# An attention-and-experts kernel: first stage in units of 2, 2, 4, 4, 4 tiles, weights in a stream of their own, two heads masked by VectorE

## The chip, the cores and the metric

The kernel runs on one core of one Trainium2 chip. The metric is the device time of one execution in microseconds, in this document simply "us". PE is TensorE, DVE VectorE, ACT ScalarE, POOL GpSimd, SP SyncE (which only issues DMAs here).

## What is computed

Input x is 8 sequences of 256 tokens of 128 numbers: 2048 tokens, 16 tiles of 128 tokens. Four layers, each added to x after a layer norm:

```python
    x = x + _layernorm(_L0_attn_ref(_layernorm(x, axis=-1), L0_attn_gamma, L0_attn_beta, L0_attn_Wqkv, L0_attn_Wout), axis=-1)
    x = x + _layernorm(_L0_ffn_ref(_layernorm(x, axis=-1), L0_ffn_weight, L0_ffn_bias, L0_ffn_delta_w, L0_ffn_delta_act), axis=-1)
```

The first is linear attention with 16 heads of 8 and elu + 1 on queries and keys, the second a matmul with input and weight quantised to 4-bit floats; the third (`_L1_attn_ref`) is gated linear attention with 16 heads of 64, the fourth (`_L1_ffn_ref`) a layer of experts that are found by product keys.

The last one, for every token and each of 8 heads: scores s1 and s2 of 32 keys each, the 10 largest of the 32x32 sums s1 + s2, a softmax over these 10, and a weighted sum of the experts they name:

```python
vals, best = jax.lax.top_k(all_scores, TOPK)
scores = jax.nn.softmax(vals, axis=-1)
h = jnp.einsum('bsd,bshkd->bshk', x, w_down)
h = jax.nn.gelu(h, approximate=False) * scores
out = jnp.einsum('bshk,bshkd->bsd', h, w_up)
```

## The kernel before

**Stages.** The work is cut into streams. The *front* (layers 1 and 2, up to the normed and transposed input `a2T` of layer 3) takes 4 tiles at a time, so there are 4 fronts. It uses the PSUM banks 3 and 4 for everything, and most of its DVE instructions go over 128x512 elements. The gated attention works on units of 2 tiles (one sequence), 8 units: *gla* (projections, gates, states; all its matmuls go through the one bank 0, one after the other), *mix* (four groups of scores, outputs and mean squares, banks 1 and 2 in turn, then `w_o`), and *tail* (the two layer norms after it). The expert layer works by tiles, k = 0 to 15: ACT copies the key scores of tile k out of bank 7 (L484), DVE finds the 10th largest sum per head (`choosing`, 8 steps choose0 to choose7, first line L725), POOL builds the 32x32 grid of sums of each head (`grids`, L372), ACT masks it (`cuts`, L502: Prelu with a steep slope sends all below the 10th to a huge negative number) and takes its exponential (`probabilities`, L511), PE transposes and adds up the 8 heads in banks 5 and 6 (L1164), DVE multiplies by the GELU of the down projection (`product`, L793), PE applies `w_up` (L1139), and DVE and POOL finish with a layer norm. The GELUs (`hidden`, L472) come four per unit of two tiles; before the first of the four a table of functions is loaded, and after the last one the program loads the table of Exp and Ln again (L475).

**What sets the order.** Every engine runs its instructions in order. Within an engine a step of a stream is the piece between two `yield`s, and the order in which the streams take turns is written out by hand as a string of letters per engine (`TURNS`): F front, G gla, M mix, T tail, C choosing, P cuts, X probabilities, H hidden, A grids, N last norm or outputs, Q queries, B the bank-7 work of PE. `side_by_side` first starts each stream up to its first `yield`, then each letter moves its stream on by one step.

**In the first front** the preparation of weights stands in line: ACT does Tanh of the deltas and a table load ahead of all else, POOL does `tweak` to a power and 13 steps of masks after its first rstd, DVE quantises the FFN weight (12 instructions) between `ln0c` and `q0`, and clears `k_bd` and `v_bd` (L908, L909) between `masked` and `attn`; ACT scales `w_q` and `w_o` (L460, L462) and copies the transposed FFN weight. Each layer norm of a front goes through POOL for the power -1/2 (L395: 128x8 for the first, 128x4 for the others), while DVE centres the input (L840), and then scales it (L844).

**carry()** (L642) writes one element by a DVE memset of its own in front of a series of instructions; it stands at 184 places.

## Time and profile before

| | us |
|---|---|
| median of 3 runs | 602.87 (598.86 to 602.91) |
| the profiled execution | 605.8 |
| its span, first to last instruction | 604.1 |

The span leaves 1.7 us outside. The mean granted clock of PE is 0.929 of full speed. A row of "windows" gives, for a stretch of the span, the busy time of each engine in it, with the number of instructions. Four stretches are used all through: until ACT takes the scores of tile 0 (start to 145.2 us), from there to those of tile 7 (361.1), to those of tile 15 (562.9), and to the end. "Idle before" in a row of lines is the time for which the engine stood still directly ahead of this instruction, with what ended it.

### The profile page before, as it was taken

The page shows a single profiled execution, that of the slowest core. Times are in us where ns is not written, and L with a number is a line of the kernel's source. Part 1 is how long each engine was busy: PE and PEld are TensorE (multiplying, and loading weights), DVE is VectorE, ACT ScalarE, POOL GpSimd, SP SyncE. Part 2 cuts the span into 40 slices and gives each one's busy share as a digit, 9 for nine tenths or more (in the row PEclk, how much of TensorE's full clock was granted, in tenths as well). Part 3 has the DMA queues.
Part 4 walks back from the last instruction along what each step waited for, and adds up shares of the span by engine and source line. Part 5 has one row for each costly group of instructions (what it writes and reads, how often), then busy time and mean ns, then how long its engine had stood idle before and what let it go on. Part 6 is the DMA issues. An engine that isn't in the chain of part 4 may idle for free.

```text
span 604.1 us, 8713 instructions
## 1 busy us (share of the span) xinstructions
PE 489.9 (81%) x2825; PEld 398.4 (66%) x2825; DVE 422.0 (70%) x1804; ACT 457.8 (76%) x606; POOL 349.1 (58%) x267
## 2 busy tenths in 40 slices
PE   2512877979699899999999999999899988667684
PEld 1411454767487678778777877788688867656674
DVE  5576358898679888889699887757776855754621
ACT  2300422626897999888699999999999999897893
POOL 4011201324843776566676973974987699396580
PEclk9955588999989999999999999999999999778789
DMA  6100000000000000000000000000000000000000
GB/s 205 25 17 0 1 0 18 2 0 2 0 1 1 2 2 0 2 1 10 0 2 8 4 0 10 0 2 2 10 1 1 2 10 0 2 9 1 1 10 9
DMA packets 8126, 5.57 MB, mean 9 GB/s; under 512 B 1665, under 2 KB 7698, under 8 KB 8082
## 3 DMA queue, kind: packets, MB, share of 16 engines
q1 hardware_dynamic: 8082, 5.03, 2.9%
q8 instruction: 22, 0.36, 0.2%
q14 instruction: 22, 0.18, 0.1%
HBM read 3.98 MB, written 1.05 MB: 8 GB/s over the span
## 4 chain that ended last, share of the span: by engine, by line
ACT 31%; DVE 26%; PE 23%; issue 13%; POOL 5%; DMA 1%; SPq 1%; POOLq 0%; DVEq 0%; ACTq 0%
ACT grid L511 9%; ACT grid L502 9%; PE ps L1164 3%; POOL grid L372 3%; PE ps L1273 3%; DVE cand_rest L747 2%; PE ps L1109 2%; DVE top L742 2%; ACT rms L617 2%; DVE top L752 2%; ACT gl L472 2%; ACT L472 1%; DVE hT L793 1%; PE ps L1139 1%; PE ps L1332 1%
## 5 line engine op out<-in xcount | busy, mean ns | idle before, releaser
L372 POOL TENSOR_TENSOR grid<-scores 128x1024 f32<-128x1024 f32 x128 | 242.4, 1915 | 25.8 <-PE ps L1164 25.8
L502 ACT ACTIVATE grid<-grid,neg_last 128x1024 f32<-128x1024 f32 x128 | 142.3, 1138 | 2.4 <-DVE last_log L764 2.0
L1164 PE MATMUL ps<-ident,grid 128*128 128x128 f32 x1024 | 132.3, 279 | 14.5 <-ACT grid L511 10.2
L511 ACT ACTIVATE grid<-grid,last_log 128x1024 f32<-128x1024 f32 x128 | 141.9, 1137 | 0.3
L1164 PEld LDWEIGHTS ps<-ident,grid 128*128 128x128 f32 x1024 | 120.3, 145 | 28.9 <-ACT grid L511 18.2
L395 POOL TENSOR_TENSOR rstd<-var_eps,neg_half 128x4 f32<-128x4 f32 (+1 forms) x20 | 27.3, 1366 | 98.2 <-DVE var_eps L823 84.9
L427 POOL TENSOR_TENSOR qs<-qs,rms 128x512 f32<-128x512 f32 x32 | 40.9, 1279 | 29.0 <-ACT rms L620 29.0
L1109 PE MATMUL ps<-a3T,w_downT 128*128 128x256 f32 x128 | 36.3, 408 | 11.7 <-ACT gl L472 10.2
L1139 PE MATMUL ps<-w_up,hT 128*128 128x128 f32 x256 | 37.2, 307 | 8.6 <-issue 5.3
L1139 PEld LDWEIGHTS ps<-w_up,hT 128*128 128x128 f32 x256 | 35.4, 220 | 11.1 <-issue 6.0
L725 DVE MAX8 best<-scores 128x8 f32<-128x32 f32 x256 | 25.3, 177 | 24.4 <-issue 24.4
L1273 PE MATMUL ps<-a2T,w_q 128*128 128x256 f32 x128 | 36.3, 408 | 5.2 <-DVE qs L987 3.2
L1323 PE MATMUL ps<-att,v_bd 128*128 128x256 f32 x128 | 37.4, 395 | 2.9 <-issue 2.3
L1332 PE MATMUL ps<-sq,half_mean 128*128 128x512 f32 x64 | 33.9, 612 | 5.2 <-DVE qs L1029 5.1
L1109 PEld LDWEIGHTS ps<-a3T,w_downT 128*128 128x128 f32 x128 | 22.7, 195 | 19.9 <-ACT gl L472 14.6
L1313 PE MATMUL ps<-qs,k_bd 128*128 128x256 f32 x128 | 33.7, 385 | 2.0 <-DVE x L1042 1.2
L1273 PEld LDWEIGHTS ps<-a2T,w_q 128*128 128x128 f32 x128 | 23.6, 198 | 14.7 <-DVE qs L987 7.0
L1355 PE MATMUL ps<-w_o,qs 128*128 128x128 f32 x256 | 31.5, 277 | 1.4 <-POOL qs L427 1.4
L793 DVE TENSOR_TENSOR hT<-ps,gl 128x1024 f32<-128x1024 f32 x16 | 19.5, 1218 | 17.6 <-PE ps L1164 17.6
L1355 PEld LDWEIGHTS ps<-w_o,qs 128*128 128x128 f32 x256 | 29.9, 192 | 2.8 <-POOL qs L427 2.7
L987 DVE SCALAR_TENSOR_TENSOR qs<-ps,shrink 128x512 f32<-128x512 f32 x32 | 21.8, 682 | 12.9 <-PE ps L1273 12.7
L1029 DVE TENSOR_SCALAR qs<-ps 128x512 f32<-128x512 f32 x32 | 21.9, 685 | 12.4 <-ACT sq L611 12.2
(200 smaller groups left out, 975.0 us busy)
## 6 DMA issues: line engine op xcount, KB each, us to landing
xin<-in_L_attn_x SPq DMA_DIRECT2D x4, 256.0 KB, 2.8
out<-x SPq DMA_DIRECT2D x8, 128.0 KB, 1.8
qs<-in_L_attn_Wq SPq DMA_DIRECT2D x1, 512.0 KB
qs<-in_L_attn_Wo SPq DMA_DIRECT2D x1, 512.0 KB
w_downT<-in_L_ffn_W_down SPq DMA_DIRECT2D x1, 512.0 KB, 4.5
w_up<-in_L_ffn_W_up SPq DMA_DIRECT2D x1, 512.0 KB, 5.8
w_qkv<-in_L_attn_Wqkv SPq DMA_DIRECT2D x1, 192.0 KB, 2.7
w_k<-in_L_attn_Wk SPq DMA_DIRECT2D x1, 128.0 KB
```

The lines of the kernel that those rows point to most:

```text
L372: pool.tensor_tensor(grid[:, n % GB, :, :], s[:, 2 * h, :].unsqueeze(2).broadcast_to([P, NS, NS]), s[:, 2 * h + 1, :].unsqueeze(1).broadca ...
L427: pool.tensor_tensor(chunks, chunks, rms[:, g % 2, :].rearrange("p (c r i) -> p c r i", c=2, r=GRP), ALU.mult).then_inc(S["o_used"], 1)
L502: nc.scalar.activation(g, g, ACT.Prelu, bias=neg_last[:, k % SLOTS, h:h + 1], alpha=STEEP).then_inc(X["cut_done"], 1)
L511: nc.scalar.activation(g, g, ACT.Exp, bias=last_log[:, k % SLOTS, h:h + 1])\
L1109: last = mm(ps[:, 7, n * UT:(n + 1) * UT], w_downT[:, 2 * i + n, :], a3T[:, :], start=True, stop=True)
L1139: last = mm(ps[:, 7, 0:P], hT[:, c, :], w_up[:, c, :], start=(c == 0), stop=(c == EC - 1))
L1164: last = mm(ps[:, 5 + c // 4, (c % 4) * P:(c % 4 + 1) * P], w[:, c * P:(c + 1) * P], ident[:, :], is_transpose=True, start=(h == 0 and c % ...
L1273: last = mm(ps[:, 0, r * UT:(r + 1) * UT], w_q[:, n // 2, n % 2 * 2 + r, :], hidden, start=True, stop=True)
L1313: last = mm(ps[:, 1 + g % 2, k * 256:(k + 1) * 256], k_bd[:, b, q, 2 * c + k, :], qs[:, b, q, :, cols], start=True, stop=True)
L1323: last = mm(dst, v_bd[:, b, q, n, :], att[:, g % 2, k, :, :].rearrange("p r i -> p (r i)"), start=True, stop=(n == 0))
L1332: mm(ps[:, 1 + g % 2, :], half_mean[:, :], sq[:, g % 2, :], start=True, stop=True)\
L1355: last = mm(ps[:, 1, t * P:(t + 1) * P], o_n[:, b, n // GRP, n % GRP, t * P:(t + 1) * P], w_o[:, n // GRP, n % GRP, :], start=(n == 0), st ...
```

## The change

- The front works on units of 2, 2, 4, 4 and 4 tiles: five fronts. The first two read and write half as many columns per instruction. One sequence is a gla unit, so the first two fronts feed units 0 and 1, each later one two units. The two `masked` instructions of a front become one.
- The preparation of the weights is a stream W with steps of its own on POOL (3), ACT (3), DVE (12) and PE (1), placed by the turn strings. `k_bd` and `v_bd` are cleared by POOL; the quantised weight has tiles of its own and its transpose goes through bank 7.
- The first gla unit takes the banks 0 and 6 in turn, the first mix unit the banks 1, 2, 5 and 7.
- From tile 6 on, heads 3 and 7 (20 grids of 128) are not masked by ACT. ACT takes the exponential of the whole grid into PSUM (`powers`, banks 3 and 4, free after the last front), and DVE writes (grid >= 10th largest) * power into the grid (stream E, `masks`). There is one `powers`, so ACT waits for the mask before it writes the next. DVE also makes `last` and `log_whole`, one small instruction each for each of these ten tiles.
- `carry()` is left out at all places but the one ahead of the 8 MATCH_REPLACE of a tile.
- All four turn strings are new.

```diff
-FRONTS = N_TOK // FUT
+FRONT_TILES = 2, 2, 4, 4, 4
+FRONTS = len(FRONT_TILES)
...
+FIRST_SHARED = 6
+DVE_HEADS = (3, 7)
+
+
+def by_dve(n):
+    return n // HX >= FIRST_SHARED and n % HX in DVE_HEADS
+
+
+def share(n, dve):
+
+    return sum(by_dve(m) == dve for m in range(n))
...
-             ACT="FFFFFFFFGGFGFFGFFGGMGGMMGMMGMFMMGGFGMGMGMCMMFGMHMHCFMCHPHXFCPGPPGFXXPXFPPMXPCGXXMXMCGPPMCGPMPXPGMXMX"
-                 "XPPPXCCMPXXFXGPXXGPHPPHXHMPHXCMMFGMPGFMXGPXCGCMXXMPPPXXMFXFCGPXGPFPXPPXXXCFCHHPHMPHXCGPMXGMXPPXPGMMC"
-                 "PCMGXXXMPXCPPPPXMPXPXPXXGFXGCXCHPHPPHPHPMXCMFXXGMPGXPMPGXXCMCGPXMXMXCPPXPXXMPPGXCPXXCHGPPHPHPPHXGCXX"
-                 "GXMXGPPPXGMXMCPCXXPPPMXMCPPXXMXMPXPXMGXPXCPCGXHPHPPHPHXMPCXPXMPMXXCXPXCXPXPMMXPMCPMXPMPXXXPPCXCXHPHP"
-                 "PHPHPPCPPXXXXXCXCXPPPCPXXPXXPPXXCXXCHPPHPHPHPPCXXXXXXPCPXCPXPXPPXPPXPXPXXPXXX",
...
+             ACT="FFWFFFWWFFGGFGFFFGFGGMMMFMMFMMGGFMGFFGFFGCGHHMHHCMCCMPPXMMPPXMMXFPPXMXPXCPXCXFPGXPGGFPGXFCFXPFXPPXXP"
+                 "PCFXGXHGHCHPPPGHMGCPMMGXXMGMXFPPMMXXMXPPXCXCPGXPGFXPXPFXGPPXMCMGMXGMMPFCXPCMHMHHGMFFPPPXHXCXPPPGFGXX"
+                 "PPXMXCXXMCGGMPPPGMMPXGXCMXMPPXPXXPMFXXCCHPPHXHGPGHXFXCXGMPPPMXMGXXMGXMCGCMPPMPCXXXPMPXPXXCXXCHGPGHPP"
+                 "HHCXGPPMGXXXPMXCMGXCXXPGMMCPPPXXPMMXXXXHPHGMGCCXXHPPHPCPXMPXXXPMMXXXCCMXPMPXPCXXPXMMXPPXMCXCHPHHPPHC"
+                 "XXPXXPXXXCPXCXPCPPXXXPXPXPXCXXCHPHPHPPHCXXXXXPCXCPPPPXXXXXXPPPXXXX",
...
+             DVE="FFFFFFFWWWWWFWWFWWWWWFFFFFFFFFFFFFFFFFFFFFFFFFFFFFFFFGFFGGGGGFGFGFMFFFMFFFFMFFFFFFFFFMMFFFFMFMFFFMFF"
+                 "FFGFTFGTTGTFTGTQGQGFCFCGCGMCFMFCFCFMCFFFFCCMFMFFFFFMMFCFFCCMFFCFFCFCFTCTTTTFTFNFQFGQFGFFGCCFCGNCFCGN"
...
+def first_tile(f):
+    return sum(FRONT_TILES[:f])
+
+
+def front_of(u):
+
+    f = max(f for f in range(FRONTS) if first_tile(f) <= u * T)
+    return f, u * T - first_tile(f)
...
+def gla_bank(u, i):
+
+    return 6 if u == 0 and i % 2 else 0
+
+
+def mix_bank(u, g):
+    return (1, 2, 5, 7)[g] if u == 0 else 1 + g % 2
...
+        powers = ps[:, 3:5, :].rearrange("p b n -> p (b n)")
...
-            sp.dma_start(xin[:, 0, :, :], x_dram[0]).then_inc(L["x_in0"], 16)
+            sp.dma_start(xin[:, 0, 0:FRONT_TILES[0], :], x_dram[:, 0:FRONT_TILES[0], :]).then_inc(L["x_in0"], 16)
...
-            def setup():
-
+            def weights():
+                yield 0, "pow"
                 pool.wait_ge(C["first"], 4)
-
                 pool.wait_ge(C["tweaked"], 2)
                 pool.tensor_tensor(tweak[:, :], twos[:, :], tweak[:, :], ALU.pow).then_inc(C["pow_done"], 1)
-                for t, v in ((tri, 1.0), (head_mask, 1.0), (rms_eps, RMS_EPS), (den_eps, DENOM_EPS),
+                yield 0, "masks"
+                for t, v in ((head_mask, 1.0), (den_eps, DENOM_EPS), (tri, 1.0), (rms_eps, RMS_EPS),
...
+                pool.wait_ge(C["setup_step"], SETUP_STEPS)
+                yield 0, "zero"
+                pool.memset(k_bd[:, :, :, :, :], 0.0).then_inc(C["k_zero"], 1)
+                pool.memset(v_bd[:, :, :, :, :], 0.0).then_inc(C["v_zero"], 1)
...
-            act.wait_ge(L["ld_ffn"], 64)
-            nc.scalar.activation(tweak[:, :], deltas[:, :], ACT.Tanh, scale=4.0).then_inc(C["tweaked"], 1)
-            act.wait_ge(C["tweaked"], 1)
-            nc.scalar.activation(tweak[:, :], tweak[:, :], ACT.Copy, scale=0.5).then_inc(C["tweaked"], 1)
-            nc.scalar.preload_act_table_set(EXP_LN)
-
-            def setup():
+            def weights():
+                yield 0, "tanh"
+                act.wait_ge(L["ld_ffn"], 64)
+                nc.scalar.activation(tweak[:, :], deltas[:, :], ACT.Tanh, scale=4.0).then_inc(C["tweaked"], 1)
+                act.wait_ge(C["tweaked"], 1)
+                nc.scalar.activation(tweak[:, :], tweak[:, :], ACT.Copy, scale=0.5).then_inc(C["tweaked"], 1)
+                nc.scalar.preload_act_table_set(EXP_LN)
+                yield 0, "scaled"
                 act.wait_ge(L["ld_gla"], 16 * 9)
-
                 nc.scalar.activation(w_q[:, :, :, :].rearrange("p q r v -> p (q r v)"), w_q_raw, ACT.Copy,
                                      scale=HD ** -0.5).then_inc(C["scaled_w"], 1)
                 nc.scalar.activation(w_o[:, :, :, :].rearrange("p q r n -> p (q r n)"), w_o_raw, ACT.Copy,
                                      scale=g_norm[:, 0:1]).then_inc(C["scaled_w"], 1)
+                yield 0, "wT"
                 act.wait_ge(C["wT_in"], 1)
-                nc.scalar.activation(ffn_wT[:, :], ps[:, 4, 0:P], ACT.Copy).then_inc(C["wT_out"], 1)
+                nc.scalar.activation(ffn_wT[:, :], ps[:, 7, 0:P], ACT.Copy).then_inc(C["wT_out"], 1)
...
+                    if by_dve(n):
+                        continue
...
-                    act.wait_ge(X["cut_done"], n + 1)
+                    if by_dve(n):
+                        i = share(n, True)
+
+                        if i:
+                            act.wait_ge(X["masked"], i)
+                        else:
+                            act.wait_ge(S["a2T_sb"], FRONTS)
+                        act.wait_ge(X["log_whole"], k - FIRST_SHARED + 1)
+                        act.wait_ge(X["grid_done"], n + 1)
+                        nc.scalar.activation(powers, g, ACT.Exp, bias=log_whole[:, k % SLOTS, h:h + 1])\
+                            .then_inc(X["power_done"], 1)
+                        continue
+                    act.wait_ge(X["cut_done"], share(n, False) + 1)
...
-                nc.scalar.activation(aT[:, :], ps[:, 3, :], ACT.Identity, scale=gamma[:, 0:1],
+                nc.scalar.activation(aT[:, 0:n_tok], ps[:, 3, 0:n_tok], ACT.Identity, scale=gamma[:, 0:1],
...
+            def weights():
                 steps = Steps(dve, C["wq_step"], 0, 11)
+                yield 0, "w0"
                 dve.wait_ge(C["pow_done"], 1)
-                for _ in quantise(ffn_w[:, :].rearrange("p (n k) -> p n k", k=BLK), quantised_w, mag_w, mag_w, quantised_w,
-                                  w_amax[:, :], w_pow2[:, :], tweak[:, 0:NBLK], lambda: dve.wait_ge(C["wq_step"], steps.n), steps.did, C["ready"]):
-                    pass
+                for n in quantise(ffn_w[:, :].rearrange("p (n k) -> p n k", k=BLK), quantised_w[:, :, :],
+                                  mag_w[:, :, :], mag_w[:, :, :], quantised_w[:, :, :], w_amax[:, :], w_pow2[:, :],
+                                  w_scale[:, :], w_inv[:, :], tweak[:, 0:NBLK], steps.need, steps.did, C["ready"]):
+                    yield 0, f"w{n}"
...
-                        carry()
...
+                        if k >= FIRST_SHARED:
+                            V.tensor_reduce(last[:, k % SLOTS, :], tp[:, :, TOPK:TOPK + 1], axis=AX.X, op=ALU.max)\
+                                .then_inc(X["lasts"], 1)
...
+                        if k >= FIRST_SHARED:
+                            V.scalar_tensor_tensor(log_whole[:, k % SLOTS, :], log_norm[:, :], -1.0, tp[:, :, 0],
+                                                   ALU.mult, ALU.subtract).then_inc(X["log_whole"], 1)
...
+            def masks():
+                for i, n in enumerate(n for n in range(TILES * HX) if by_dve(n)):
+                    k, h = n // HX, n % HX
+                    yield k, f"mask{h}"
+                    dve.wait_ge(X["power_done"], i + 1)
+                    dve.wait_ge(X["lasts"], k - FIRST_SHARED + 1)
+                    V.scalar_tensor_tensor(flat(grid[:, n % GB, :, :]), flat(grid[:, n % GB, :, :]),
+                                           last[:, k % SLOTS, h:h + 1], powers, ALU.is_ge, ALU.mult)\
+                        .then_inc(X["masked"], 1)
...
-                for b in range(NSEQ):
-                    V.tensor_tensor(kv0[:, b, :, :], ps[:, 3, b * 256:(b + 1) * 256].rearrange("p (k e) -> p k e", k=2),
-                                    head_mask[:, :].unsqueeze(1).broadcast_to([P, 2, P]),
-                                    ALU.mult).then_inc(S["kv_masked"], 1)
-                if setup:
-                    V.memset(k_bd[:, :, :, :, :], 0.0).then_inc(C["zeroed"], 1)
-                    V.memset(v_bd[:, :, :, :, :], 0.0).then_inc(C["zeroed"], 1)
+                V.tensor_tensor(kv0[:, 0:ft // 2, :, :].rearrange("p b k e -> p (b k) e"),
+                                low.rearrange("p (n e) -> p n e", e=P),
+                                head_mask[:, :].unsqueeze(1).broadcast_to([P, ft, P]),
+                                ALU.mult).then_inc(S["kv_masked"], 1)
...
-                    pe.wait_ge(X["prob_done"], n + 1)
+                    if by_dve(n):
+                        pe.wait_ge(X["masked"], share(n, True) + 1)
+                    else:
+                        pe.wait_ge(X["prob_done"], share(n, False) + 1)
...
+                def bank_free(i):
+
+                    sharing = i - 2 if u == 0 else i - 1
+                    if sharing >= 0:
+                        after(*used[sharing])
+                    return gla_bank(u, i)
...
-                    if g >= 2:
+                    if u and g >= 2:
```

## Rows read from the trace of the kernel before

**Rows 1.** The page, busy time of the engines over the whole span.
```profile
PE 489.9 (81%) x2825; PEld 398.4 (66%) x2825; DVE 422.0 (70%) x1804; ACT 457.8 (76%) x606; POOL 349.1 (58%) x267
```

**Rows 2.** Windows by stage: from:to, length, busy by engine, PE clock, DMA share, GB/s.
```profile
0.00:145.20 145.20, 88.20 (x354) 62.94 (x355) 95.59 (x286) 41.81 (x77) 30.32 (x45) 0.82 0.10 28
145.20:361.10 215.90, 199.09 (x1191) 162.72 (x1190) 181.55 (x790) 194.18 (x259) 146.16 (x104) 0.99 0.01 2
361.10:562.90 201.80, 176.26 (x1098) 148.60 (x1098) 129.93 (x650) 191.72 (x241) 151.32 (x104) 0.95 0.01 4
562.90:604.10 41.20, 26.35 (x184) 24.17 (x184) 14.96 (x80) 30.08 (x32) 21.32 (x16) 0.88 0.02 7
```

**Rows 3.** Windows of the first front and after it, columns as in rows 2.
```profile
0.00:33.00 33.00, 14.76 (x47) 10.80 (x47) 16.38 (x44) 8.92 (x12) 6.68 (x24) 0.97 0.37 105
33.00:61.20 28.20, 3.41 (x14) 2.50 (x12) 20.04 (x70) 0.88 (x2) 4.79 (x4) 0.50 0.03 9
61.20:145.20 84.00, 70.03 (x295) 49.65 (x296) 59.17 (x175) 32.02 (x63) 18.85 (x17) 0.88 0.01 4
```

**Rows 4.** Timeline of the first front: start, length, engine, line, idle before.
```profile
5.41 2.02 POOL L395 TENSOR_TENSOR rstd<-var_eps,neg_half 128x8 f32<-128x8 f32 x1 [3.54 <-DVE var_eps L836]
...
11.09 0.78 ACT L521 ACTIVATE aT<-ps,beta,gamma 128x512 f32<-128x512 f32 x1
...
14.76 0.69 DVE L887 TENSOR_SCALAR fqT<-ps 128x512 f32<-128x512 f32 x1
27.07 1.76 DVE L909 MEMSET v_bd<- 128x2048 f32 x1 [0.38 <-issue]
33.05 0.70 DVE L920 TENSOR_TENSOR ps<-ps,a 128x512 f32<-128x512 f32 x1 [2.17 <-PE ps L1215]
...
62.46 0.60 ACT L551 ACTIVATE a2T<-ps 128x512 f32<-128x512 f32 x1 [12.01 <-PE ps L1171]
```

**Rows 5.** Lines by form, DVE and POOL: busy us, mean ns, idle before.
```profile
L840 DVE TENSOR_TENSOR ps<-ps,mv 128x512 f32<-128x512 f32 x8 | 5.5, 689 | 0.0
L840 DVE TENSOR_TENSOR ps<-ps,gla_mv 128x256 f32<-128x256 f32 x8 | 3.4, 423 | 0.0
L793 DVE TENSOR_TENSOR hT<-ps,gl 128x1024 f32<-128x1024 f32 x16 | 19.5, 1218 | 17.6 <-PE ps L1164 17.6
L642 DVE MEMSET carrier<- 1x1 f32 x184 | 10.9, 59 | 2.3 <-DMA xin<-in_L_attn_x 1.9
L395 POOL TENSOR_TENSOR rstd<-var_eps,neg_half 128x4 f32<-128x4 f32 x16 | 19.2, 1203 | 84.9 <-DVE var_eps L823 84.9
L433 POOL TENSOR_TENSOR gla_rstd<-gla_var,neg_half 128x2 f32<-128x2 f32 x16 | 11.4, 710 | 26.0 <-DVE gla_var L823 25.8
```

**Rows 6.** Lines by form, ACT, columns as in rows 5.
```profile
L502 ACT ACTIVATE grid<-grid,neg_last 128x1024 f32<-128x1024 f32 x128 | 142.3, 1138 | 2.4 <-DVE last_log L764 2.0 <-POOL grid L372 0.2
L472 ACT ACT_TABLE_LOAD x10 | 12.8, 1283 | 0.2
```

**Rows 7.** Timeline of ACT around one table load, columns as in rows 4.
```profile
151.64 0.63 ACT L620 ACTIVATE rms<-rms 128x512 f32<-128x512 f32 x1
152.28 1.28 ACT L472 ACT_TABLE_LOAD   x1
153.58 0.60 ACT L472 ACTIVATE gl<-ps 128x512 f32<-128x512 f32 x1
```

**Rows 8.** Two DVE lines by source: duration ns min/median/max.
```profile
L764 DVE SCALAR_TENSOR_TENSOR last_log<-log_norm,top_d x16: 154/174/1755, 165.0 to 575.2; 128x8 f32<-128x8 f32 x16
...
L1003 DVE SCALAR_TENSOR_TENSOR kv_add<-kv_add,ref_step,ps x32: 346/348/349, 94.9 to 466.8; 128x128 f32<-128x128 f32 x32
```

**Rows 9.** Waits: who waited for whom, total us, times, longest.
```profile
POOL grid L372 <- PE ps L1164: 25.8, 12, 8.3
DVE best L725 <- issue: 24.4, 10, 11.3
```

**Rows 10.** Windows, columns as in rows 2.
```profile
200.00:320.00 120.00, 113.34 (x701) 93.55 (x700) 101.56 (x440) 108.19 (x147) 82.39 (x58) 1.00 0.01 2
```

294 lines of the change are left out of this document (147 added, 147 removed).

## The prediction

> **What bounds the kernel now.** I read the page first [rows 1]: no engine is full over the whole span, PE and ACT are the busiest, so the limit must change from stage to stage. I therefore cut the span at three marks that stand in both orders, ACT's copy of the key scores of tile 0, 7 and 15 [rows 2]. The reader sees four regimes. In stage 1 (145.2 us) every engine idles: ACT works 42 us of it, PE 88, DVE 96. In stage 2 (215.9) PE is busy 92%, ACT 90%, DVE 84%, all three near full. In stage 3 (201.8) ACT is alone: 95%, with PE at 87% and DVE at 64%. Stage 4 (41.2) is the rest of the last tiles. Then the timeline of the first front [rows 3, 4]: until `a2T` is copied at 62.5 nothing of the gated attention can start, and this is a chain in which DVE, PE, ACT and POOL wait for each other; from 33 us on PE does 3.4 us of work in 28.
>
> The sum is made against the profiled execution, 605.8 us (span 604.1). The median of the runs is 602.87, 2.9 less.
>
> **Stage 1, the first front.** A DVE instruction of 128x512 takes 0.69 us, one of 128x256 0.42 [rows 5], so each on the chain gives 0.27. Up to the arrival of the attention output (33.05) eight of them, 2.2; PE's 14.8 us in that stretch [rows 3] halve, and I take 6.4 of the 7.4 as on the path, since the key projection lies beside the ELU of q; five ACT instructions 1.0; POOL's power falls from 2.02 [rows 4] to the 1.20 of four columns [rows 5], 0.8; fewer statistics 0.5. The stream W takes things off the path: ACT's xnT came 1.6 us after its matmuls because of the table load ahead of it (no idle ahead of 11.09 [rows 4]; nrm was there at 8.2 and its transposes take 1.1), the quantiser kept DVE until 14.76, 0.8 after the matmul of q (11.92 + 2.07), and the clear of `v_bd` kept DVE until 28.8, 0.7 after the denominators [rows 4]. The memsets cost POOL about as much (3.6 us), between ln3b and ln4b, where it waits for the DVE's quantiser. But W also adds: ACT now does Tanh, a copy and a table load of 1.28 between exp(q) and exp(k), and DVE's w0 to w4, ahead of phik, wait for POOL's power: 2.2 on the path. The masks on POOL (3 us) end then just when `masked` wants them. Sum 2.2+6.4+1.0+0.8+0.5+1.6+0.8+0.7-2.2 = 11.8. From 33 to 61: 16 DVE instructions 4.3, statistics and aggregates 2.5, PE 1.7, ACT 0.2, four powers from 1.20 to 0.71 [rows 5] less what the centring hides 1.6, carries 0.3: 10.6. `a2T` comes at 40, 22.4 earlier.
>
> **Stage 1, from a2T to the scores of tile 0.** Before: 84.0 us, DVE 59.2 busy in it, 70% [rows 3]. Counting the DVE letters up to the first C: before, the second front (4 tiles), 4 steps of the third, 17 steps of gla, 13 of mix, 6 of tail; after, a front of 2 tiles, 10 steps of the third front, 14 of gla, 8 of mix, 6 of tail. A four-tile front costs DVE 29 us (the 36.4 until 61.2 less weights 3.8 and memsets 3.5), a two-tile one 29*0.42/0.69 = 17.7, ten steps 9.4. So fronts fall from 32.5 to 27.1, gla by 3 steps of 1 us, mix by 5 of 0.69: 59.2-11.8 = 47.4 us. At 70% this is 68 us; bounds: 84 (nothing is gained but the shift) and 56 (at the 85% of rows 10). Extra banks for unit 0 help it to the middle; I take 70. The mark comes at 110: **-35**, between -21 and -49.
>
> **Stage 2.** The work that left stage 1 comes back. DVE: before 30 steps of the third front and the fourth, 54.5 us; after, 24 steps and two whole fronts, 77.6; plus 3 of gla, 3 of mix, less one tile's output, +24; carries off, at most 70*0.06 [rows 5], of which I count 3 less what is hidden, 2: 181.6 to about 205. PE: 3.2 tiles of front more (18.2 us for four tiles in rows 3, at the granted 0.50 for a good part, so half of it warm, 2.3 a tile) and 5 of gla and mix: 199 to 211. ACT: 10 more. At the shares of before (DVE 84%, PE 92%) this is 245 or 229. DVE has shown 85% over 120 us [rows 10], and its share was set partly by PE; I take 236: **+20**, between +13 and +29.
>
> **Stage 3.** ACT's order has 65 cuts and 63 exponentials here before, 49 and 61 after: 18 instructions that follow each other at 1.04 (1.138 each, overlapping by 0.1 [rows 6]), -18.8. The new order is worse in one thing. Between the first and the last GELU of a unit, each step that needs Exp or Ln makes a table load, and one to come back. Before there are two such windows, seven loads beyond the 16 of the GELUs (two of the ten on L472, five elsewhere [rows 6]). Written out, the new string has them in units 1, 2, 3 and 5: 2+4+2+5 = 13. Six more, one in stage 2 and five in stage 3. A switch costs 1.30 from the end of the Exp to the start of the GELU [rows 7], so +6.5. ACT 191.7-18.8+6.5+0.6 = 180; at 95%, 189.5. DVE gets 16 masks at the price of L793, which also reads 1024 elements from PSUM and as many from SBUF (1.218 [rows 5]), 19.5, and two small ones per tile; `log_whole` is L764's twin, 0.17 in the median and 1.76 at worst [rows 8], so 0.3 to 1.9 a tile. DVE 130 to about 153, 81%: it holds. PE 177 of 190 would be 93%, as in stage 2, POOL 151, 80%. I take 191: **-11**, between 0 (PE stays at 87%) and -12. The first mask must follow the last front's `a2T`; it does in ACT's order.
>
> The Trainium skill ("ScalarE: Activation LUTs", What ACT_TABLE_LOAD costs) says a switch costs 1283 ns plus a drain of about 1380, 2.66 us. The trace shows the 1283, and 0.02 between it and its neighbours [rows 7]; by the page's figure the six switches would cost 16 instead of 8, and the sum would come out 8 us higher. I go by the row.
>
> **Stage 4.** Three cuts and one exponential fewer, 4 us of ACT's 30; POOL with 21 in 41 doesn't bound it. **-4**, between 0 and -5.
>
> Sum: -35+20-11-4 = -30. 605.8-30 = 575.8; I predict **576**.
>
> **The rivals.** (A) The forecast, 58%; its own range is 563 to 590.
> (B) DVE becomes the bound, 19%. It goes from 422 to about 445 us of work in a shorter time, in order, and all of it that is late delays PE's banks. For it: 84 to 85% wherever it is pressed [rows 2, 10]. Against it: 64% in stage 3. Stage 2 then takes 245 (+29), stage 1 gives 30, stage 3 gives 3 and the end 2: 600; about half of this case lies below 596.8.
> (C) The orders fit better than the shares of before, 15%. Stage 2 grows only by PE's bound of +13, stage 1 gives 42: -44, 562. For it: a busy PE isn't at its peak, and 25.8 us of POOL's idleness is waiting for PE [rows 9], which would shrink with it.
> (D) Slower: the hand-over, 8%. ACT may write `powers` only after DVE has done the mask before, and DVE's mask stands in its queue behind waits of its own, the longest of which is 11.3 us for scores [rows 9]. Behind ACT stand all other cuts, behind PE's transposes the banks. With 20 masks it eats the whole gain at 30/20 = 1.5 us each, and is slower by over 1% from 1.8; at 2.2 the time is 620. Against it: two masks a tile, each with four or five ACT instructions between.
> The Trainium skill ("SBUF — State Buffer", Who interferes with whom) adds that a DVE instruction with two SBUF inputs is blocked by a GpSimd one that reads SBUF, with one it isn't. L764 with two and L1003 with one SBUF input behave so [rows 8]; by that rule the mask, whose second input is in PSUM, is not among the blocked.
>
> **How the numbers follow.** About 1% is what a measurement can tell from no change. Faster by over 1% means below 596.8: A, C and half of B, 0.82. Within 1%: the other half of B and a little of D, 0.12. Slower: 0.06. The range of 8 in 10 runs from 556, which leaves out the best part of C (adding all lower bounds would give 553), to 600, which leaves out D and the upper part of B.
>
> **What would show each step.** L551 first at 40 (37 to 44); the first L484 at 110 (96 to 124), the eighth 236 after that, the sixteenth 191 later, 37 to the end. 31 table loads in place of 25. The mask at 1.2 us with a minimum next to its maximum; `log_whole` with a maximum near 1.8. ACT 446, DVE 445, POOL 354 busy, PE within 2% of before or lower by its cold part: the first 60 us at a granted 0.50 [rows 3] shorten. I am wrong in stage 1 if the first scores come after 124 (then the chain of gla and mix, not DVE's work, sets it), in stage 2 if it takes over 245, in stage 3 if ACT's share falls below 90%, with waits of L511 on the mask in first place.

## The result

The changed kernel takes 598.35 us in the median (12 runs, 595.91 to 601.26), the kernel before 602.91 (12 runs on the same chip, 598.86 to 606.3): ratio 0.9913, with a 95% interval of 0.9885 to 0.994. That is faster by 0.9%, where 576 was forecast. Its profiled execution took 598.24 with a span of 596.1.

The windows by stage, cut at the same three marks as rows 2 (the start of ACT's copy of the scores, now L523, of tiles 0, 7 and 15; columns as there):

```profile
0.00:107.96 107.96, 68.50 (x278) 47.36 (x278) 68.77 (x209) 34.82 (x69) 27.19 (x46) 0.98 0.12 35
107.96:350.41 242.45, 217.01 (x1285) 177.19 (x1285) 208.23 (x803) 205.54 (x279) 155.52 (x109) 0.99 0.01 3
350.41:556.25 205.84, 178.86 (x1090) 151.27 (x1088) 155.48 (x625) 181.33 (x229) 154.02 (x106) 0.94 0.01 4
556.25:596.10 39.85, 24.34 (x176) 22.54 (x176) 18.93 (x75) 25.88 (x27) 18.08 (x14) 0.89 0.02 7
```

| stage | before | forecast | after | change |
|---|---|---|---|---|
| 1 | 145.2 | 110 | 108.0 | -37.2 |
| 2 | 215.9 | 236 | 242.5 | +26.5 |
| 3 | 201.8 | 191 | 205.8 | +4.0 |
| 4 | 41.2 | 37 | 39.9 | -1.3 |

Stage 1 gives what was forecast and stage 2 takes somewhat more of it back. The 145.2 is at the long end: in the profiles of five kernels below that run the old orders up to this mark it is 140.9 to 145.3, so the gain is 33 to 37 us. The clock of 0.98 in the first row can't be read as it stands; the last section says why. The step that failed is stage 3: ACT (fourth figure pair of the row) does work for 181 us, as forecast, but in 205.8 us: it is 88% busy and no longer 95%. In that row every engine is below 90%, and DVE is at 76%.

The mask L836, `last_log` L818 and `log_whole` L821 by source, over the whole span (duration ns min/median/max):

```profile
L836 DVE SCALAR_TENSOR_TENSOR grid<-grid,last,ps x20: 1262/1276/1282, 361.3 to 584.1; 128x1024 f32<-128x1024 f32 x20
L818 DVE SCALAR_TENSOR_TENSOR last_log<-log_norm,top_d x16: 146/282/1923, 128.0 to 566.7; 128x8 f32<-128x8 f32 x16
L821 DVE SCALAR_TENSOR_TENSOR log_whole<-log_norm,top x10: 157/160/167, 334.1 to 566.8; 128x8 f32<-128x8 f32 x10
```

Waits in stage 3 that touch the masks or the two chains beside them (who waited for whom, total us, times, longest):

```profile
POOL grid L411 <- PE ps L1239: 16.5, 8, 5.4
...
ACT top_e L527 <- DVE top_d L806: 6.9, 4, 3.8
...
PE ps L1239 <- DVE grid L836: 5.5, 3, 3.5
...
ACT ps L560 <- DVE grid L836: 1.4, 2, 1.0
```

No wait for a mask is long: PE waits three times, 5.5 us in all, ACT twice, 1.4 us. POOL's 16.5 us for PE were 17.2 in the same stage before the change, and ACT's 6.9 us for `top_d` (a step of the choosing) were 6.1. From the timeline one mask of tile 6, ACT first:

```profile
366.27 1.10 ACT L560 ACTIVATE ps<-grid,log_whole 128x1024 f32<-128x1024 f32 x1
```

and DVE (start, length, line):

```profile
368.49 0.21 DVE L806 TENSOR_TENSOR top_d<-top 128x80 f32<-128x80 f32 x1
...
371.11 0.65 DVE L818 SCALAR_TENSOR_TENSOR last_log<-log_norm,top_d 128x8 f32<-128x8 f32 x1 [1.20 <-ACT log_norm L530]
...
372.96 1.40 DVE L1047 SCALAR_TENSOR_TENSOR k_bd<-ps,grow 64x512 f32<-64x512 f32 x2
374.39 1.28 DVE L836 SCALAR_TENSOR_TENSOR grid<-grid,last,ps 128x1024 f32<-128x1024 f32 x1
```

The exponential ends at 367.37, its mask starts at 374.39: the grid lay 7.0 us in DVE's queue behind choosing steps of tile 7. Over the 20 masks this gap is 0 to 9.3 us, 3.3 in the median. Two readings compete: the delay of the grids, or the 1.28 us that each mask takes from DVE's in-order queue.

### The profile page after: what moved, and what is told of

Same layout as the page of the kernel before. It is cut to its first block, busy times and chain, and to the rows that moved or that the text cites. A ratio compares the mean times of both kernels' runs of the same rounds, so it can differ in the third digit from the quotient of the medians.

```text
span 596.1 us, 8677 instructions
## 1 busy us (share of the span) xinstructions
PE 488.7 (82%) x2827; PEld 398.4 (67%) x2827; DVE 451.4 (76%) x1711; ACT 447.6 (75%) x600; POOL 354.8 (60%) x274
## 4 chain that ended last, share of the span: by engine, by line
DVE 34%; PE 22%; ACT 19%; POOL 12%; issue 11%; DMA 0%; ACTq 0%; POOLq 0%; DVEq 0%
POOL grid L411 6%; ACT grid L543 4%; ACT grid L564 3%; PE ps L1239 3%; DVE cand_rest L799 3%; PE ps L1181 3%; DVE best L779 2%; PE ps L1359 2%; DVE bn L878 2%; DVE top L803 2%; DVE top L794 2%; POOL rstd L434 2%; POOL qs L464 2%; PE ps L1435 2%; PE ps L1211 2%
## 5 line engine op out<-in xcount | busy, mean ns | idle before, releaser
L411 POOL TENSOR_TENSOR grid<-scores 128x1024 f32<-128x1024 f32 x128 | 242.8, 1917 | 37.5 <-PE ps L1239 31.1
L1239 PE MATMUL ps<-ident,grid 128*128 128x128 f32 x1024 | 132.0, 279 | 15.8 <-DVE grid L836 11.7
L543 ACT ACTIVATE grid<-grid,neg_last 128x1024 f32<-128x1024 f32 x108 | 119.4, 1138 | 1.2 <-DVE last_log L818 1.0
L564 ACT ACTIVATE grid<-grid,last_log 128x1024 f32<-128x1024 f32 x108 | 120.2, 1138 | 0.2
L434 POOL TENSOR_TENSOR rstd<-var_eps,neg_half 128x4 f32<-128x4 f32 (+2 forms) x25 | 28.8, 1152 | 81.0 <-DVE var_eps L886 72.3
L1211 PE MATMUL ps<-w_up,hT 128*128 128x128 f32 x256 | 37.5, 309 | 8.1 <-DVE hT L860 8.1
L1181 PE MATMUL ps<-a3T,w_downT 128*128 128x256 f32 x128 | 37.5, 419 | 6.5 <-ACT gl L511 5.5
L420 POOL TENSOR_TENSOR x_rstd<-x_var,neg_half 128x1 f32<-128x1 f32 x16 | 9.1, 568 | 47.0 <-DVE x_var L869 47.0
L1359 PE MATMUL ps<-a2T,w_q 128*128 128x256 f32 x128 | 34.7, 397 | 2.6 <-DVE k_bd L1047 1.7
L1403 PEld LDWEIGHTS ps<-att,v_bd 128*128 128x128 f32 x128 | 22.6, 189 | 21.0 <-DVE att L1087 10.7
L1435 PE MATMUL ps<-w_o,qs 128*128 128x128 f32 x256 | 33.0, 288 | 4.0 <-POOL qs L464 3.7
L1435 PEld LDWEIGHTS ps<-w_o,qs 128*128 128x128 f32 x256 | 31.7, 202 | 5.8 <-POOL qs L464 5.5
L1181 PEld LDWEIGHTS ps<-a3T,w_downT 128*128 128x128 f32 x128 | 23.9, 205 | 13.3 <-ACT gl L511 8.2
L667 ACT ACTIVATE sq<-ps 128x512 f32<-128x512 f32 x32 | 18.8, 588 | 15.7 <-PE ps L1406 15.5
L836 DVE SCALAR_TENSOR_TENSOR grid<-grid,last,ps 128x1024 f32<-128x1024 f32 x20 | 25.5, 1275 | 6.7 <-ACT ps L560 6.5
```

Of the source, the lines that this page charges most:

```text
L411: pool.tensor_tensor(grid[:, n % GB, :, :], s[:, 2 * h, :].unsqueeze(2).broadcast_to([P, NS, NS]), s[:, 2 * h + 1, :].unsqueeze(1).broadca ...
L434: pool.tensor_tensor(rstd[:, 0:n], var_eps[:, 0:n], neg_half[:, 0:n], ALU.pow).then_inc(S["rstds"], 1)
L543: nc.scalar.activation(g, g, ACT.Prelu, bias=neg_last[:, k % SLOTS, h:h + 1], alpha=STEEP).then_inc(X["cut_done"], 1)
L564: nc.scalar.activation(g, g, ACT.Exp, bias=last_log[:, k % SLOTS, h:h + 1])\
L1181: last = mm(ps[:, 7, n * UT:(n + 1) * UT], w_downT[:, 2 * i + n, :], a3T[:, :], start=True, stop=True)
L1211: last = mm(ps[:, 7, 0:P], hT[:, c, :], w_up[:, c, :], start=(c == 0), stop=(c == EC - 1))
```

## Experiments

All times are medians beside runs of the kernel before on the same chip (603.4, 602.9, 604.3, 604.2 and 604.5 in the five groups); intervals are those of the ratio to it. "Old" and "new" order mean the orders of steps (`TURNS`) of the kernel before and of the changed one. Where only letters of an order move, the edit is told with one line of it; `...` stands where an edit is cut. A kernel was run 4 to 12 times. Stages are read from one profiled execution of each kernel, which lies up to 3 us off its median (585.8 against 588.57 for the kernel with the masks left out), so a difference of 2 or 3 us between two stages says little by itself.

**Masks out of the changed kernel.** All cuts go back to ACT, in its order right behind the cut of the head before:

```diff
-FIRST_SHARED = 6
+FIRST_SHARED = 16
...
-                  "XXPXXPXXXCPXCXPCPPXXXPXPXPXCXXCHPHPHPPHCXXXXXPCXCPPPPXXXXXXPPPXXXX",
+                  "MCXCHPHHPPPHCXXPXXPXXXCPPXCXPCPPPXXXPXPXPPXCXXCHPHPHPPPHCXXXXXPCXCPPPPPPXXXXXXPPPPXXXX",
```

> The changed kernel with all 128 grids masked by ACT again: its order has the 20 cuts back, each right behind the cut of the head before it; fronts, weights, banks and all other orders are those of the change. Theory 1 (the hand-over to DVE costs about what ACT saves): stage 3 and 4 together take the same as in the changed kernel, 246 us, within 3, total within 3 us of 598. Theory 2 (the masks on DVE are worth their 20 us of ACT, but the new orders fit badly in stage 3 for another reason, the table loads among them): stage 3 grows by 8 to 15, total 605 to 613.

**No masks at all for the 20 heads.** ACT's exponential in place, DVE gets nothing:

```diff
-                        if i:
-                            act.wait_ge(X["masked"], i)
...
-                        nc.scalar.activation(powers, g, ACT.Exp, bias=log_whole[:, k % SLOTS, h:h + 1])\
-                            .then_inc(X["power_done"], 1)
+                        nc.scalar.activation(g, g, ACT.Exp, bias=log_whole[:, k % SLOTS, h:h + 1])\
+                            .then_inc(X["masked"], 1)
```

> The changed kernel with the masks of the 20 grids left out: ACT takes the exponential of these grids in place and PE waits for ACT alone; the output is not the reference's. ACT's work is that of the changed kernel, DVE has 25.5 us less, and no exponential waits for the mask before it. Theory 1: this is the time without the hand-over, 8 to 15 us less than the changed kernel, mostly in stage 3. Theory 2: DVE is at 75% in stage 3 and hardly missed; 0 to 4 us less.

Measured: 605.74 (1.0001 to 1.0054) and 588.57 (0.9702 to 0.9824). Stage 3 of each, from the windows, first without masks on DVE:

```profile
354.19:565.58 211.39, 174.15 (x1090) 146.91 (x1088) 132.27 (x593) 197.02 (x244) 152.42 (x106) 0.98 0.01 3
```

and then with the 20 masks left out:

```profile
349.85:546.52 196.67, 172.51 (x1090) 147.08 (x1088) 134.47 (x609) 181.19 (x228) 150.69 (x105) 0.97 0.01 4
```

The first time is at the lower end of its second theory, the second in the range of its first: both losses exist. ACT is at 93% and 92%. Its 15.8 us less work shorten the stage by 14.7, so in these orders the relief of ACT is worth nearly what the prediction said. With the masks on DVE the stage is 205.8: 9.1 of the 14.7 are given back (by the medians of the whole kernels 9.8 of 17.2). And without masks the new order needs 211.4 where the old one needs 201.8: a second loss.

**What the masks cost: work or delay.** In one kernel DVE does an operation of the mask's size into a spare buffer at each mask's place; nobody waits for it, and it waits for no exponential. In the other everybody waits for DVE as with the mask, but the operation is on one column:

```diff
-                    V.scalar_tensor_tensor(flat(grid[:, n % GB, :, :]), flat(grid[:, n % GB, :, :]),
-                                           last[:, k % SLOTS, h:h + 1], powers, ALU.is_ge, ALU.mult)\
-                        .then_inc(X["masked"], 1)
+                    V.scalar_tensor_tensor(idle[:, 1, :], idle[:, 0, :],
+                                           last[:, k % SLOTS, h:h + 1], powers, ALU.is_ge, ALU.mult)\
+                        .then_inc(C["idled"], 1)
```

> The changed kernel with its 20 masks' work on VectorE, but nobody waits for it: ScalarE takes the exp of the 20 heads in place, TensorE goes on from that, and at the place of each mask VectorE runs an operation of the same size (two inputs, one of them in PSUM) into a spare buffer. The 20 grids' masks are left out of the result. The changed kernel without this work and without the hand-over took 588.6. Theory W (VectorE's 20 x 1.28 = 26 us of work is what costs the 9.8 us): 596 to 599, stage 3 204 to 206. Theory D (the delay costs them: a grid waits in VectorE's queue a median of 3.3 us between ScalarE's exp and the mask, then 1.28 us, and TensorE waits for it): 588 to 591, stage 3 197 to 199. A mixture lies between.

```diff
+                    V.tensor_scalar(grid[:, n % GB, 0, 0:1], grid[:, n % GB, 0, 0:1], 1.0, None,
+                                    ALU.mult).then_inc(X["masked"], 1)
```

> The changed kernel with the hand-over, but next to no work in it: ScalarE takes the exp of the 20 heads in place, VectorE runs at the place of each mask an operation on one column, TensorE waits for that, and ScalarE's next exp of such a head waits for it too. The 20 grids' masks are left out of the result. Theory W (work): 588 to 591. Theory D (delay): 594 to 598, stage 3 202 to 205, TensorE's transposes wait for the small operation as they waited for the mask.

Measured: 595.38 (0.9819 to 0.994) and 588.75 (0.9706 to 0.9845), stage 3 of 203.2 and 196.0. Against 588.57 with neither, the work alone costs 6.8 us, the delay alone 0.2, both together 9.8. All four runs with the work alone (594.0 to 597.3) lie above all eight without it (585.8 to 593.5), so most of the price is the work of DVE, although DVE is busy 76% of the stage. The remaining 3.0 are within the spread of the runs (the changed kernel's go from 595.9 to 601.3). The stage with the work alone:

```profile
349.72:552.93 203.21, 177.60 (x1090) 151.38 (x1088) 155.28 (x625) 181.27 (x228) 153.32 (x106) 0.95 0.01 4
```

A wait that grew against the kernel without the work is one behind DVE's queue: ACT for `top_d`, 6.1 us, 2.0 without.

**Where the price is paid.** Cut at every tile's scores, the 9.1 us of stage 3 are not spread over it. From the scores of tile 9 to those of tile 13 the changed kernel and the one with the masks left out take the same time within 0.2 us, stretch by stretch, with DVE 67% to 86% busy and seven masks in it. The price is in the stretches of tile 13 (20.24 for 17.83 us) and tile 14 (29.78 for 24.78), and 2.4 us more follow in stage 4. Here are those of tiles 11 and 14, first the changed kernel, then the one with the masks left out:

```profile
459.94:481.91 21.97, 20.79 (x129) 17.26 (x128) 18.82 (x79) 20.43 (x26) 15.42 (x12) 1.00 0.02 7
526.47:556.25 29.78, 22.82 (x138) 19.62 (x136) 17.51 (x66) 23.57 (x28) 26.50 (x17) 0.83 0.02 5
...
457.76:479.72 21.96, 20.49 (x129) 17.31 (x128) 16.74 (x76) 20.42 (x26) 15.40 (x12) 1.00 0.02 7
521.74:546.52 24.78, 18.40 (x139) 16.20 (x136) 13.50 (x63) 23.55 (x27) 23.50 (x16) 1.00 0.02 6
```

In the stretch of tile 14 ACT has one wait of 3.8 us for `top_d` (0.6 with the masks left out): a mask stands in DVE's order before the choosing steps of this tile, and ACT's next exponentials behind them. The kernel with the work alone has the same picture (20.02 and 28.40 us, ACT's wait 3.6). The busy share of DVE doesn't tell the two cases apart: at 86% in the stretch of tile 11 the masks are free, at 59% in that of tile 14 they cost 5.0 us.

The rows show one thing more that no run took apart. The same matmuls of the stage kept PE busy 172.5 us at a granted clock of 0.97 with the masks left out, and 178.9 at 0.94 in the changed kernel; in the stretch of tile 14 it is 18.4 at 1.00 and 22.8 at 0.83. PE was at the lower of its two levels for about 24 us of the stage instead of 10, and how much of the 9.1 us comes by that way is open.

**Masks sooner.** Each mask is moved ahead to where its exponential had ended, past 1 to 9 steps of DVE:

```diff
-                  "ECCCNCMCNENCCCTTTTTCCECNCCCNTNQCEQCECCCNCNENCCCCENCCCCCCCECNNENENENNNN",
+                  "MCCCENCMCNNCCCTTTTTCECCENCCCNTNQCQCECCCNECNNCCECCNCCCECCCCCNNENENENNNN",
```

> The changed kernel with the masks moved ahead in VectorE's order, each past the steps that ran between the end of its exp and its start in the changed kernel's profile (past 1 to 9 steps, 0.8 to 9.1 us, for 15 of the 20), nothing else. Theory D (delay): the transposes get the masked grids sooner, 593 to 597. Theory W (work): the same work in another order, 597 to 601. A third possibility, that the steps passed over (choosing steps, layer norms of the tails) are the more urgent ones, would show as 600 to 606 with ScalarE waiting longer for top_d.

Measured: 610.58 (1.0061 to 1.0189), 12 us slower than the changed kernel, the third possibility and beyond it. Its waits in stage 3:

```profile
POOL grid L411 <- PE ps L1239: 21.8, 9, 5.4
DVE grid L836 <- ACT ps L560: 11.9, 8, 2.2
ACT top_e L527 <- DVE top_d L806: 8.2, 4, 3.6
```

The grids hardly lay in the queue any more (0.04 us in the median from the end of the exponential to the mask, 3.3 in the changed kernel), and the kernel became slower, which speaks once more against the delay of the grids. Once the order changed, ACT's exponentials came later than in the profile that the places were taken from: DVE now stood before eight masks for 11.9 us, with the choosing steps behind it.

**The same in the old order.** The kernel before without the 20 cuts (it leaves these masks out), and the kernel before with the 20 masks on DVE, each placed where its exponential would be done:

```diff
-                    act.wait_ge(X["cut_done"], n + 1)
+                    if by_dve(n):
+                        act.wait_ge(X["grid_done"], n + 1)
+                        act.wait_ge(X["last_log"], k + 1)
+                    else:
+                        act.wait_ge(X["cut_done"], share(n, False) + 1)
```

> The kernel before with the cut of heads 3 and 7 of tiles 6 to 15 left out: ScalarE takes these 20 heads' exp straight from the grid, VectorE gets nothing. Left out are the 20 cuts, so these heads' weights aren't masked. ScalarE has 20 x 1.14 = 23 us less work, some 15 to 16 of them in stage 3 and 5 in stage 4. Theory A (ScalarE's work set stage 3 of the kernel before, as the prediction had it): stage 3 falls from 201.8 to 185 to 190, the whole to 585 to 590. Theory B (its 95% were not the limit; the order and the chain from grid to output were): stage 3 stays at 197 to 202, the whole at 598 to 603. If A holds, the 12.6 us that the masks on VectorE cost in this same order (615.95 against 603.4) are really 25 to 30 us of hand-over.

```diff
+    if by_dve(n):
+        nc.scalar.activation(powers, g, ACT.Exp, bias=log_whole[:, k % SLOTS, h:h + 1])
...
+        V.scalar_tensor_tensor(flat(grid[:, n % GB, :, :]), flat(grid[:, n % GB, :, :]),
+                               last[:, k % SLOTS, h:h + 1], powers, ALU.is_ge, ALU.mult)
```

> The kernel before, with the two heads of tiles 6 to 15 masked by DVE and nothing else of the change: its own orders, without the 20 cuts on ACT and with a mask on DVE at the place of its order that ran when ACT had the exponential ready. Theory 1: stage 3 stays at 202, within 3 us, total 600 to 606. Theory 2: ACT was at 95% in stage 3, so stage 3 falls by 8 to 13 and the total comes to 588 to 594.

Measured: 590.36 (0.9745 to 0.9868) and 615.95 (1.0133 to 1.0231). Stage 3 without the cuts:

```profile
357.10:549.60 192.50, 171.60 (x1098) 145.08 (x1098) 129.60 (x650) 176.74 (x226) 151.84 (x105) 0.98 0.01 4
```

and with the masks:

```profile
360.17:573.09 212.92, 179.41 (x1098) 150.54 (x1098) 149.59 (x681) 177.03 (x226) 152.12 (x105) 0.94 0.01 4
```

Without the cuts 15.0 us less of ACT's work shorten the stage by 9.3, and ACT is at 92%, between the two expectations. The masks then put 20.0 us of work on DVE and bring the hand-over with it, and both together cost 20.4 us of the stage, though DVE is busy only 70% of it; 615.95 is above both expectations. In the order that was written with the masks in it work and hand-over cost 9.1. Work and hand-over weren't taken apart in the old order: PE waited 10.7 us for masks there and ACT 15.3 for `top_d` (6.8 without the masks), so both may have a part. The price is spread over the whole stage (3.6, 3.3 and 3.4 us in the stretches of tiles 7 to 9, where the new order pays 1.7 in all). So a mask has no fixed price; the order it stands in sets it.

**Masks later in the old order.** Nine of them go back past 1 to 5 steps:

```diff
-                  "CMCGQGEMGMCNCGMCCCENCNCGECTTTTTGMNMMCCCCCECTNMCMNCEQQMNMCMCCCNCECNCCTTTENTTCCCCTENCCCNQCQCENCCCCENCN"
+                  "CMCGQGMGMECNCGMCCCNECNCGECTTTTTGMNMMCCCCCCTENMCMNCEQQMNMCMCCCNCCNCECTTTENTTCCCCTNCCCNEQCQCENCCCCENCN"
```

> e3_before_masks (the masks on VectorE in the order of the kernel before, 615.95) with 9 of the 20 masks moved back in VectorE's order past the choosing steps and others that follow (1 to 5 steps, 0.7 to 3.5 us each), so that they stand behind the end of their exp about as far as in the changed kernel. Theory P (where the masks stand among the choosing steps sets their price): 607 to 612, ScalarE's wait for top_d below 10 us in stage 3 (15.3 in e3_before_masks). Theory L (the 26 us of VectorE's work cost the same wherever they stand): 614 to 618.

Measured: 623.31 (1.0282 to 1.0357). Both theories fall. In stage 3:

```profile
POOL grid L388 <- PE ps L1214: 25.2, 11, 6.6
PE ps L1214 <- DVE grid L815: 22.1, 11, 3.6
ACT top_e L504 <- DVE top_d L785: 11.5, 4, 4.0
```

ACT's wait for `top_d` fell from 15.3 to 11.5 us as intended, and PE's wait for masks rose from 10.7 to 22.1, with POOL's grids behind it (18.6 before the move). The work is the same and the time 7.4 us longer, so in the old order the lateness of the masks costs too, unlike in the new one. Neither of the two places was a good one.

**Half as many masks.** In the changed kernel head 7 is cut by ACT again, with the cuts back in its order:

```diff
-DVE_HEADS = (3, 7)
+DVE_HEADS = (3,)
```

> The changed kernel with one head of each tile (3) masked by VectorE instead of two, head 7 cut by ScalarE again: 10 masks. Without masks it took 605.7, with 20 it takes 598.35. If relief and price are even in the number of masks: 602. If the first masks relieve as much but cost less, because VectorE has room for them (75% busy in stage 3 with 20, 64% with none): 596 to 600. If the price is mainly one of the choosing steps on the way, which every tile has once: 602 to 605.

Measured: 599.12 (0.9889 to 0.9966). The first ten masks give 6.6 of the 7.4 us, the second ten are within what can be told from nothing. ACT is at 91% in stage 3, DVE at 69%:

```profile
350.31:558.43 208.12, 176.67 (x1090) 149.71 (x1088) 143.35 (x617) 188.98 (x236) 152.50 (x106) 0.96 0.01 4
```

**The order of the second half by itself.** At tile 7 nearly the same steps remain on every engine in both kernels. So the remaining ones can be put in the other kernel's order, first the old ones behind the new first half (no masks on DVE), then the reverse; one line of POOL's:

```diff
-                  "AAANTAAAATNAAAAAANANAAAAAANAAAAAAANNAAAANNNN",
+                  "AAAANAATATANANAAAAAANAAANAAAAAAAANAAAANANNNN",
```

> The changed kernel without the masks on VectorE (as in e1_no_masks, 605.7), and with the orders of the kernel before on all four engines from tile 7 on: every engine's remaining steps (232 of ScalarE's, 172 of VectorE's, 188 of TensorE's, 115 of GpSimd's; all but 1 to 6 of them remain at that point in both kernels) in the order that they have there. Stages 1 and 2 are those of e1_no_masks. Theory O (the new orders of the second half are why stage 3 takes 211.4 without masks against 201.8 before): stage 3 falls to 200 to 204, the whole to 594 to 598. Theory S (the second half starts from another state, or the other parts of the change cost there: the steps' own extra work, the banks): stage 3 stays at 209 to 213, the whole at 603 to 608.

```diff
-                  "ATANANAAAAAANAAANAAAAAAAANAAAANANNNN",
+                  "ATNAAAAAANANAAAAAANAAAAAAANNAAAANNNN",
```

> The kernel before with the orders of the changed kernel without masks (e1_no_masks) on all four engines from tile 7 on, nothing else; the reverse of e9_old_tail. Theory O: stage 3 rises from 201.8 to 209 to 213, the whole to 611 to 616. Theory S: stage 3 stays at 200 to 204, the whole at 601 to 605.

Measured: 597.9 (0.9862 to 0.9932) and 621.89 (1.0236 to 1.033). Stage 3 with the old orders behind the new first half:

```profile
355.67:556.03 200.36, 174.67 (x1078) 147.14 (x1076) 130.43 (x588) 188.47 (x236) 147.58 (x103) 0.95 0.01 4
```

and with the new orders behind the old first half:

```profile
365.70:579.88 214.18, 176.16 (x1086) 148.20 (x1084) 131.73 (x648) 196.52 (x243) 149.30 (x102) 0.96 0.01 3
```

The stage follows the order and not the kernel: 200.4 and 201.8 with the old one, 211.4 and 214.2 with the new one. Behind the reverse crossing stage 2 is longer too (223.7), which is part of the 621.89, 6 us above the range expected.

**The table loads.** The new orders make 13 table loads in stage 3, the old ones 8; the five more stand in one unit. First, the steps that break up the GELUs of units 1, 2 and 3 are moved behind the last GELU, which leaves 23 loads of 31:

```diff
-                  "PCFXGXHGHCHPPPGHMGCPMMGXXMGMXFPPMMXXMXPPXCXCPGXPGFXPXPFXGPPXMCMGMXGMMPFCXPCMHMHHGMFFPPPXHXCXPPPGFGXX"
+                  "PCFXGXHGHHHCPPPGMGCPMMGXXMGMXFPPMMXXMXPPXCXCPGXPGFXPXPFXGPPXMCMGMXGMMPFCXPCMHMHHPPPHGMFFXXCXPPPGFGXX"
```

> The changed kernel with the steps of ACT that need Exp or Ln moved behind the last GELU of units 1, 2 and 3: 23 table loads in place of 31, 10.3 us less of ACT, all in stage 2. If the loads held stage 2 up (242 where 236 was forecast): 5 to 10 us less. If PE and DVE set stage 2, within 3 us of the changed kernel, either way, since moved steps come later.

Second, eight loads are added to the old order with nothing moved:

```diff
-                        if i == EC // 2 - 1:
+                        if i == EC // 2 - 1 or (u in (5, 6) and i < 2):
                             nc.scalar.preload_act_table_set(EXP_LN)
```

> The kernel before with eight more table loads in stage 3 and nothing moved: behind the first and the second GELU of units 5 and 6 the table of Exp and Ln is loaded, and the next GELU loads its own again. That is 8 x 1.28 = 10.3 us more of ScalarE's work. The new orders make five more loads there (6.4 us) in one unit. Theory T (table loads on a ScalarE that is 95% busy cost what they last): stage 3 rises by 8 to 10 us to 210 to 212, the whole to 611 to 614, and about 6 of the 11 to 12 us that the new orders cost are the loads. Theory O (the order itself costs them, and a load that waits beside a GELU is hidden): stage 3 rises by less than 4, the whole stays below 608.

Measured: 603.99 (0.9974 to 1.0028) and 615.75 (1.0155 to 1.0284). Fewer loads took 10 us of work off ACT in stage 2 and made that stage 6 us longer, against both expectations; nothing else was changed, so the later place of the moved steps must have cost more than the loads gave. Eight loads more cost 11.5 us, 13.1 in stage 3:

```profile
361.05:575.93 214.88, 180.69 (x1098) 152.20 (x1098) 130.32 (x650) 202.78 (x250) 150.92 (x104) 0.93 0.01 3
```

ACT's 11.1 us more work are paid in full. So the five loads would be worth 6 to 8 of the 11 us that the new orders cost, if the price is the same there. The profile of the new orders without masks speaks for it: in the stretch of tile 10, where the five stand, ACT has no idle time that could hide them.

```profile
434.95:470.91 35.96, 30.64 (x200) 25.99 (x199) 22.25 (x89) 35.73 (x41) 23.36 (x17) 1.00 0.00 0
```

Whether the later stretches give some of it back isn't shown; taking these five out of the new order without moving anything else wasn't tried.

**Crossing at tile 10 and at tile 13.** The changed kernel with its masks, then the old orders without masks, ahead of the five loads or behind them:

```diff
-    return n // HX >= FIRST_SHARED and n % HX in DVE_HEADS
+    return FIRST_SHARED <= n // HX < 9 and n % HX in DVE_HEADS
```

> The changed kernel up to tile 10 with its orders and its masks of tiles 6 to 8 on VectorE (6 masks), from tile 10 on the orders of the kernel before on all four engines, and no masks on VectorE from tile 9 on. The five extra table loads, which stand at tile 10 in the new orders, are gone. If the stretches simply add (the changed kernel reaches the scores of tile 10 at 426.5, the kernel before takes 604.1 - 440.8 = 163.3 from there): span 590, plus 1 to 2 for the cuts of tile 9 that ScalarE has again, so 592 to 595 as a time, better than both kernels. If the loads and the order of the later tiles weren't the cost: 598 to 602.

```diff
-    return n // HX >= FIRST_SHARED and n % HX in DVE_HEADS
+    return FIRST_SHARED <= n // HX < 12 and n % HX in DVE_HEADS
```

> As e17_old_tail_from_10, but with the crossing at tile 13 and the masks of tiles 6 to 11 (12 masks), so that the five extra loads stay. If the stretches add (506.2 + 604.1 - 493.2 - 25.5 = 591.6 of span for a crossing at tile 13, plus 1 for tile 12's cuts): 593 to 596, level with e17. If the loads and not the rest of the order are what the second half pays for, e18 is 3 to 6 us slower than e17: 596 to 600.

Measured: 602.52 (0.9942 to 1.0) and 596.08 (0.9819 to 0.991), stage 3 of 209.8 and 203.5. The first is above both of its ranges. The one that loses the loads is 6 us slower than the one that keeps them. From the scores of tile 10 it takes 169.9 us where the kernel before takes 163.3, and tile 12's scores come at 490.8, with the changed kernel at 481.9. In all four crossings the stretch that ends at the mark of the crossing is 3 to 8 us longer than without it (28.8 for 23.9 at tile 10, 31.3 for 24.3 at tile 13); that the engines arrive in another state than the order expects is a likely reason, but not shown. It hides the loads; so their share is not settled. The second is the fastest kernel of the study that computes everything, but its interval overlaps that of the changed one (0.9885 to 0.994).

**Few masks in the old second half**, head 3 of tiles 7 to 15 behind the crossing at tile 7:

```diff
-FIRST_SHARED = 16
-DVE_HEADS = (3, 7)
+FIRST_SHARED = 7
+DVE_HEADS = (3,)
```

> e9_old_tail (new first half, old orders from tile 7 on, no masks, 597.9) with head 3 of tiles 7 to 15 masked by VectorE, 9 masks at the places that they have in e3_before_masks. 20 masks cost 12.6 net in the old orders (relief -12.8, price 25.4). If both are even in their number: 597.9 + 9/20 x 12.6 = 603 to 605. If the first masks are cheaper than the later ones, as in the changed kernel (the first ten gave 6.6 of the 7.4): 594 to 598, which would beat both kernels. If they are dearer: 606 and more.

Measured: 598.28 (0.99 to 0.996) against 597.9 without; 603 to 605 would be the even share of the 20 masks' price. ACT has 7.5 us less work in stage 3 (181.0), DVE 6.7 more, and the stage stays at 200.5. With one mask a tile relief and price cancel in the old order; with two the price is twice the relief.

**Two smaller parts.** The mix of the first unit in two banks again, and the kernel before without its carries:

```diff
-    return (1, 2, 5, 7)[g] if u == 0 else 1 + g % 2
+    return 1 + g % 2
...
-                    if u and g >= 2:
+                    if g >= 2:
```

> The changed kernel with the first unit's mix in two banks as before (banks 1 and 2 instead of 1, 2, 5, 7), where the third and fourth group wait for the first and second to be normalised; all else as changed. If the extra banks carry stage 1: the scores of tile 0 come 3 to 6 us later (111 to 114), and the whole is 600 to 604. If the chain ahead of them or VectorE's work sets that mark: 107 to 109 and 597 to 600.

```diff
-                V.memset(carrier[:, k:k + 1], 0.0)
+                pass
```

> The kernel before without its carries (184 small VectorE instructions of 59 ns, 10.9 us of work), nothing else; the change drops them too. If the work of VectorE is paid for at the rate of the masks (6.8 of 26 us): 600 to 602. If most of them stand on a chain (they stand ahead of layer norms and choosing steps): 593 to 598. If they are hidden in waits: 602 to 604. The prediction counted 2 us for them.

Measured: 598.93 (0.9887 to 0.996), with the first scores at 107.6 (108.0 with four banks), and 604.34 (0.9992 to 1.0055). Neither part does anything that can be measured. Only the mix was put back to two banks; the second bank of the gated attention wasn't tried alone. The carries are 184 instructions of 59 ns less, but the page's busy time of DVE is not less than in rows 1 (the last section says why):

```profile
PE 484.4 (81%) x2825; PEld 395.1 (66%) x2825; DVE 425.8 (71%) x1620; ACT 458.1 (76%) x606; POOL 349.1 (58%) x267
```

## Why the prediction was wrong

The sum gave -30 us, and the two profiled executions differ by 8.0. Of the 22 between them stage 3 has 15.0, stage 2 6.5 and stage 4 2.7; stage 1 gave 2.2 more than forecast.

**Stage 1 was right, in size and nearly in its parts.** `a2T` came at 40.3 (40 forecast) and the first scores at 108.0 (110). Between them DVE was busy 46.9 us of 67.7 (47.4 of 70 forecast):

```profile
40.31:107.96 67.65, 56.35 (x245) 39.52 (x245) 46.92 (x128) 26.76 (x55) 14.96 (x16) 0.97 0.02 5
```

The sentence on the extra banks was not needed: with two banks for the mix the mark is the same.

**Stage 2 was right within its bounds.** DVE's work was 208.2 (205; its own terms give 203.6), ACT's 205.5 (204, from 194.2 + 10), PE's 217.0 (211), and DVE was busy 86% (87% assumed) and PE 90% (89%), ACT 85%. The term for PE's fronts halved the 18.2 us of the first one for the lower clock, but the same 128x128 matmul takes 0.42 us at the lower level and 0.27 at the upper (last section), so it had to be two thirds, which gives about 214. +26.5 lies between the +13 and +29 given; 6.5 us of the error of the sum are here.

**Stage 3 failed, in two terms of the same sum.** The amounts of work were right: ACT 181.3 (180), DVE 155.5 (153), PE 178.9 (177), POOL 154.0 (151), and 31 table loads in all, five of the six more in this stage. What failed is what was made of them.
The first term is "at 95%, 189.5". It kept ACT's share of before, though work was taken off ACT. With the masks left out, and nothing put on DVE for them, ACT is at 92% in the new orders (196.7 for 181.2), 5.7 us over the 191 taken; and in the old orders it falls from 95% to 92% in the same way (192.5 for 176.7, where 95% would be 186). So 95% doesn't outlast the relief, in either order. Before the relief the new orders hold ACT at 93% (211.4 for 197.0), with 5.3 us more work in it, the loads that were foreseen. Their price, full length on ACT, was right (11.5 us for 10.3).
The second term is "DVE 130 to about 153, 81%: it holds", which priced the masks' work on DVE at nothing: 9.1 us, of which the work alone is 6.5. The cover named for it was DVE's idle time, and the share of idle time decides nothing: the masks were free in stretches where DVE was 67% to 86% busy and cost 5.0 us in one where it was 59% busy, with ACT waiting 3.8 us behind DVE's queue. In the old order 20.0 us of masks cost 20.4 with their hand-over.
The two together, 5.7 and 9.1, are the 14.8 us between 191 and 205.8. Of the sign that was named for being wrong here one half came, ACT's share below 90% (88%), and the other didn't: the waits for the mask are not in first place. The bound of 0, with PE at 87%, was nearly met: PE is at 87%, and the stage grew by 4.0; whether PE holds the stage there wasn't tried.

**Stage 4** gave 1.3 instead of 4. With the masks left out it is 37.5 (the kernel of 588.57), with them 39.9: the same price again, 2.4 us.

**The rivals.** The time fell at the upper end of the range, at the 600 of (B), and half of its mechanism is what the runs show: DVE's work in order, late for the others. But it was placed in stage 2, where DVE is busiest, and judged by the share of busy time; it happened in stage 3 at 76%. (D), the wait for `powers`, was rightly held unlikely: ACT waited 1.4 us for masks in stage 3, and the hand-over without the work costs 0.2. (C) didn't happen. `log_whole` was expected with a maximum near 1.8 us and had 0.17.

**The ledger**, from the runs: new first half -6 (604.3 to 597.9); new orders of the second half, without masks, +8 (to 605.7); 20 cuts off ACT -17 (to 588.6); the masks' work on DVE +7 (to 595.4); the hand-over on top +3 (to 598.4), which is within the spread of the runs. (The kernel before had 602.9 to 604.5 beside them.) Stage 1's 37 us are real, but 26 of them are work that moves to stage 2, as foreseen. Settled are the price of the masks, that in the new orders most of it is DVE's work and not the waiting for it, and that the order of the second half costs 8 us of time. Open is how much of these 8 the five table loads are, and how much of the masks' price comes by PE's lower clock.

The Trainium skill ("ScalarE: Activation LUTs", What ACT_TABLE_LOAD costs) gives 2.66 us for a switch. Eight added loads lengthened the kernel by 11.5 us, 1.4 each; an estimate from the Trainium skill's figure would be 21. The row's 1.28 was the better price. The Trainium skill ("SBUF — State Buffer", Who interferes with whom) has it that a DVE instruction with two SBUF inputs contends with a GpSimd one that reads SBUF, and one with a single SBUF input doesn't. The traces agree: the masks, with one input in SBUF, lie between 1262 and 1282 ns, and `last_log`, with two, reaches 1923. In the changed kernel its eight long ones (389 ns and more) each began while a POOL instruction ran and ended 0.03 us after it; its eight short ones (146 to 175) met none. `log_whole`, with two as well, was never blocked in its ten (157 to 167); in six of them it began, right behind `last_log`, 0.05 us before the end of the same POOL instruction. The longest `last_log`, DVE and then POOL:

```profile
496.76 1.92 DVE L818 SCALAR_TENSOR_TENSOR last_log<-log_norm,top_d 128x8 f32<-128x8 f32 x1 [0.90 <-ACT log_norm L530]
498.60 0.16 DVE L821 SCALAR_TENSOR_TENSOR log_whole<-log_norm,top 128x8 f32<-128x8 f32 x1
...
496.74 5.67 POOL L411 TENSOR_TENSOR grid<-scores 128x1024 f32<-128x1024 f32 x3
```

The first of these three grids ends at 498.66.

## What to carry to other kernels

When work goes from a full engine to one with idle time, and both run orders that are written out, price it at its full length on the second engine until a run shows otherwise; here 20 us of it cost between 9 and 20, at 76 and 70% busy. Look for the steps that other engines wait for behind it, and not at the share of idle time. The share of busy time that the limiting engine reaches can fall when work is taken off it: here 95% became 92% in the old orders, and 93% became 92% in the new ones. To find out whether work or waiting is the price, do the work without the wait and the wait without the work, and put one kernel's order behind the other's first half.

## What was not expected of the hardware

The granted clock of stage 1 reads 0.82 before and 0.98 after, and this is not what PE had. In the changed kernel the stretch before `a2T` reads:

```profile
22.00:40.31 18.31, 2.60 (x8) 1.51 (x8) 12.12 (x44) 0.38 (x1) 6.53 (x6) 1.00 0.05 15
```

But the same operation, L1271 with four matmuls, takes 1.22 us early and 0.71 later, and between them the four of L1304 take 1.22 too:

```profile
10.29 1.22 PE L1271 MATMUL ps<-w_qkv,aT 128*128 128x128 f32 x4 [0.85 <-DVE fqT L962]
32.64 1.22 PE L1304 MATMUL ps<-ffn_wT,aT 128*128 128x128 f32 x4 [0.47 <-ACT aT L600]
50.18 0.71 PE L1271 MATMUL ps<-w_qkv,aT 128*128 128x128 f32 x4
```

The first record of the granted clock in this trace is at 48.4 us, in that of the kernel before at 24.1, and a row counts the time before it as full speed. Until then a 128x128 matmul behind others takes 0.42 us, as it does later where the clock is recorded at 0.50 (the lower of the two levels); from there on it takes 0.27. So PE ran at the lower level until 48.4 us in the changed kernel, and in the kernel before until 24.1 and again from 30.9 to 75.3. With the short falls after that it is 52 of 108.0 us now and 75 of 145.2 before: the share hardly changed. The 0.97 of the first of rows 3 and the mean of 0.929 are too high for the same reason; the rows of stages 2 to 4 are recorded throughout. PE's work up to the first scores fell from 88 to 68.5 us; there are fewer matmuls in it (278 for 354) and fewer at the lower clock, and the two weren't told apart.

184 instructions of 59 ns taken from DVE did not lower its busy time (422.0 to 425.8 us) nor the kernel's time (604.24 to 604.34). They had taken none: of the 184 records 179 lie wholly within the record of another DVE instruction. Four statistics with one of them in the kernel before, and the same four without it:

```profile
300.71 0.29 DVE L814 BATCH_NORM_STATS2 bn<-ps 128x6 f32<-128x128 f32 x1
300.73 0.06 DVE L642 MEMSET carrier<- 1x1 f32 x1
300.93 0.68 DVE L814 BATCH_NORM_STATS2 bn<-ps 128x6 f32<-128x128 f32 x3
...
294.75 0.89 DVE L814 BATCH_NORM_STATS2 bn<-ps 128x6 f32<-128x128 f32 x4
```

It is 0.90 us with it and 0.89 without. So the 2 us that the prediction counted for them were not there. The busy time even rose, mostly in `last_log`, whose rows by source in that kernel and, in rows 8, before differ in median and maximum:

```profile
L764 DVE SCALAR_TENSOR_TENSOR last_log<-log_norm,top_d x16: 154/216/1939, 159.3 to 570.9; 128x8 f32<-128x8 f32 x16
```

Its 16 instructions take 11.5 us instead of 8.0, and one line of the choosing (L733) 1.2 us more.
